# First stage: scores with the sign turned, row minimum as the exponential's bias, norm on ScalarE with scale and bias from GpSimd

**Profile.** One profiled execution on the slowest core, in us unless ns is written; L12 is line 12 of the kernel. 1 busy time (PEld: TensorE's weight loads), 2 busy tenths in 40 slices (PEclk: granted clock), 3 DMA queues, 4 the chain that ended last, 5 costly groups with the idle time before them and its releaser, 6 DMA issues.

```text
span 2323.7 us, 44759 instructions
## 1 busy us (share of the span) xinstructions
PE 2261.1 (97%) x15900; PEld 2099.4 (90%) x15900; DVE 2080.2 (90%) x4844; ACT 1676.5 (72%) x2682; POOL 1170.9 (50%) x1319
## 2 busy tenths in 40 slices
PE   8999999997899999999999999999999999999997
PEld 7988888886799999999999999999999999999996
DVE  5998999999889999999999999999998999999875
ACT  3444443433688888888888888988888878788784
POOL 3556566555244544544435445445444565654532
PEclk9999999999999999999999999999999999999999
DMA  5565555467888888888675666765667657566431
GB/s 166 182 196 169 157 162 157 123 182 222 223 213 191 232 221 210 234 211 209 176 244 163 195 189 188 211 178 168 196 187 231 173 164 218 162 193 176 127 108 46
DMA packets 282816, 427.01 MB, mean 184 GB/s; under 512 B 89376, under 2 KB 183264, under 8 KB 282592
## 3 DMA queue, kind: packets, MB, share of 16 engines
q1 hardware_dynamic: 254944, 323.47, 45.0%
q0 software_dynamic: 27648, 100.68, 19.0%
HBM read 226.65 MB, written 79.99 MB: 132 GB/s over the span
## 4 chain that ended last, share of the span: by engine, by line
PE 71%; ACT 10%; DVE 7%; POOL 6%; issue 3%; DMA 1%; DVEq 0%; SPq 0%; POOLq 0%; ACTq 0%
PE PT L1962 6%; PE Y L1971 6%; PE PT L1958 6%; PE Y L1972 6%; PE Y L1976 6%; PE PT L1959 6%; PE A L1928 6%; PE A L1933 6%; PE A L1929 5%; ACT t L1463 2%; PE A L45 2%; PE A L46 2%; PE A L47 2%; ACT pT_hi L1462 2%; PE Y L734 2%
## 5 line engine op out<-in xcount | busy, mean ns | idle before, releaser
L1509 ACT ACTIVATE g<-PT,b 128x512 f32<-128x512 f32 x384 | 263.7, 687 | 189.9 <-PE PT L1962 188.6
L1928 PE MATMUL A<-x_hi,pT_hi 128*128 128x258 f32 x1536 | 387.6, 285 | 5.3 <-DVE u L1621 5.3
L1971 PE MATMUL Y<-w,g_hi 128*128 128x256 f32 x1536 | 383.2, 283 | 0.0
L1929 PE MATMUL A<-x_lo,pT_hi 128*128 128x256 f32 x1536 | 382.5, 281 | 0.0
L1972 PE MATMUL Y<-w,g_hi 128*128 128x256 f32 x1536 | 379.2, 281 | 0.0
L1609 DVE TENSOR_TENSOR pT_lo<-t,pT_hi 128x512 fp32r<-128x512 f32 x384 | 257.6, 685 | 88.8 <-ACT t L1463 88.3
L1365 POOL DMA_DIRECT2D t<-maskT x192 | 173.5, 965 | 310.4 <-DVE t L1602 306.3
L1691 DVE TENSOR_TENSOR g_lo<-g,g_hi 128x512 fp32r<-128x512 f32 x384 | 263.1, 685 | 55.1 <-ACT g_hi L1512 55.0
L1958 PE MATMUL PT<-h_hi,w 128*128 128x512 f32 x768 | 305.7, 398 | 2.2 <-ACT h L1476 1.2
L1971 PEld LDWEIGHTS Y<-w,g_hi 128*128 128x128 f32 x1536 | 290.8, 189 | 16.3
L1962 PE MATMUL PT<-h_lo,w 128*128 128x512 f32 x768 | 302.7, 394 | 2.1 <-DVE h_lo L1685 2.0
(11 more groups left out here) (196 smaller groups left out, 5992.9 us busy)
## 6 DMA issues: line engine op xcount, KB each, us to landing
t<-maskT POOLq DMA_DIRECT2D x192, 512.0 KB, 5.3
mask<-mask SPq DMA_DIRECT2D x192, 256.0 KB, 4.8
a_adj_t<-in_adj SPq DMA_DIRECT2D x64, 512.0 KB, 4.4
maskT<-turned SPq DMA_DIRECT2D x64, 512.0 KB, 5.1
rrow<-rline SPq DMA_DIRECT2D x96, 256.0 KB, 5.0
x_rows<-rows SPq DMA_DIRECT2D x24, 1024.0 KB, 7.8
mask<-a_mask SPq DMA_DIRECT2D x64, 256.0 KB, 4.7
turned<-maskT SPq DMA_DIRECT2D x32, 512.0 KB, 7.0
```

The source lines that it names most:

```text
L1928: pe.matmul(L.A[:, t, 0:DE], hi, L.x_hi[par][:, j, :], start=(j == 0), stop=False)
L1929: pe.matmul(L.A[:, t, 0:D], hi, L.x_lo[par][:, j, :], start=False, stop=False)
L1971: pe.matmul(L.Y[:, t, :], hi, w2_part(0, f), start=False, stop=False)
```

**Timings so far.**

- time, median of 3 runs (lowest, highest): 2325.41 us (2317.04, 2330.82)
- the profiled execution's own time; its span: 2325.57 us; 2323.7 us
- busy over the span: PE, DVE, ACT, POOL: 97%, 90%, 72%, 50%
- busy in 250 to 400 us: PE, DVE, ACT, POOL: 143.05, 137.96, 60.13, 91.69 of 150 us
- busy in 400 to 550 us: PE, DVE, ACT, POOL: 139.06, 138.63, 56.38, 93.72 of 150 us
- GpSimd's long mask pass (L336), mean of one: 3636 ns

**Computes.**

```python
def _layernorm(x, axis=-1, eps=1e-05):
    m = jnp.mean(x, axis=axis, keepdims=True)
    v = jnp.var(x, axis=axis, keepdims=True)
    return (x - m) / jnp.sqrt(v + eps)

def _L0_gnn_ref(x, adjacency_matrix, W, b, attn):
    h = jnp.einsum('bni,oi->bno', x, W) + b
    ha = jnp.einsum('bmi,ij->bmj', h, attn)
    scores = jnp.einsum('bmj,bnj->bmn', ha, h)
    scores = jnp.where(adjacency_matrix == 0, -jnp.inf, scores)
    attn_weights = jax.nn.softmax(scores, axis=-1)
    x_out = jnp.einsum('bmn,bnd->bmd', attn_weights, h)
    return jax.nn.elu(x_out)

x = _layernorm(x + _L0_gnn_ref(x, adj, W, b, attn))
x = _layernorm(x + _L1_gnn_ref(x, adj, ...))
```

**Patch.** The scores leave TensorE negative: the folded weights `mid` and the column `shift_col` are stored with the sign turned. The mask then is +1e30 where there is no edge, the row reduction takes a minimum (`least`), and the exponential is taken with scale -1 and `least` as its bias; the separate negation goes. GpSimd makes, beside rstd, the negated mean `nm` and the product `nmr`, and ScalarE makes the norm as one Identity pass with that scale and bias, ahead of the ELU's exponential of its slot. VectorE's order changes with it: the projections come after the negative part instead of ahead of it. At the end of the stage two of the later exponentials are called in a slot of their own ahead of the rest. Declarations, the memset of `minus` to -1.0 and the end of the stage on VectorE (its norm calls leave) are left out here.

```diff
--- before.py
+++ after.py
@@ -256,7 +258,7 @@
 
         def store_x1(b, k):
 
-            sp.wait_ge(s_ln, LN * (NT * b + k + 1))
+            sp.wait_ge(s_nx, NT * b + k + 1)
             sp.dma_start(x1_dram[b * NT + k], xo[:, k % 2, :]).then_inc(s_st[k % 2], 16)
 
         sp.dma_start(w_in[:, :, :], W.rearrange("(k p) i -> p k i", p=P)).then_inc(s_w, 16)
...
@@ -341,8 +344,11 @@
             i = k % 2
             pool.wait_ge(s_ln, LN * n + 4)
             pool.tensor_tensor(ve[:, i:i + 1], mv[:, i, 1:2], eps[:, :], ALU.add).then_inc(s_rs, 1)
-            pool.wait_ge(s_rs, 2 * n + 1)
+            pool.tensor_tensor(nm[:, i:i + 1], mv[:, i, 0:1], minus[:, :], ALU.mult).then_inc(s_rs, 1)
+            pool.wait_ge(s_rs, 4 * n + 1)
             pool.tensor_tensor(rstd[:, i:i + 1], ve[:, i:i + 1], half[:, :], ALU.pow).then_inc(s_rs, 1)
+            pool.wait_ge(s_rs, 4 * n + 3)
+            pool.tensor_tensor(nmr[:, i:i + 1], nm[:, i:i + 1], rstd[:, i:i + 1], ALU.mult).then_inc(s_rs, 1)
 
         for k in range(3):
             mask1_tile(0, k, k < 2)
...
@@ -368,10 +374,11 @@
         for k in range(KD):
             act.activation(wT[0][:, k, :], PT[:, k * BANK:k * BANK + D], ACT.Copy).then_inc(s_whi, 1)
 
-        def fold_hi(step, to):
+        def fold_hi(step, to, sign):
 
             act.wait_ge(s_fold, 2 * step + 1)
-            act.activation(to[0][:, :, :], mem.A[:, step, :].rearrange("p (k d) -> p k d", d=D), ACT.Copy).then_inc(s_fhi, 1)
+            act.activation(to[0][:, :, :], mem.A[:, step, :].rearrange("p (k d) -> p k d", d=D), ACT.Copy,
+                           scale=sign).then_inc(s_fhi, 1)
 
         def proj_hi(b, par, p):
             part, c, k = p // (NC * KD), p % (NC * KD) // KD, p % KD
...
@@ -390,8 +397,8 @@
                                ACT.Copy).then_inc(s_phi, 1)
 
         def softmax_exp(b, k):
-            act.wait_ge(s_nm, NT * b + k + 1)
-            act.activation(t[k % 2][:, :], t[k % 2][:, :], ACT.Exp, bias=nmx[:, k % 2:k % 2 + 1]).then_inc(s_p, 1)
+            act.wait_ge(s_t, NT * b + k + 1)
+            act.activation(t[k % 2][:, :], t[k % 2][:, :], ACT.Exp, bias=least[:, k % 2:k % 2 + 1], scale=-1.0).then_inc(s_p, 1)
 
         def transposed_hi(b, k, start):
 
...
@@ -402,14 +409,24 @@
                 gs = slice(g * BANK, (g + 1) * BANK)
                 act.activation(pT[k % 2][0][:, gs], PT[:, gs], ACT.Copy).then_inc(s_thi, 1)
 
+        def norm(b, k, start):
+            n = NT * b + k
+            i = k % 2
+            act.wait_ge(s_rs, 4 * (n + 1))
+            if not start:
+                act.wait_ge(s_st[i], 16 * (NT // 2 * b + k // 2))
+            if n >= 2:
+                act.wait_ge(s_uv, 2 * (n - 1))
+            act.activation(xo[:, i, :], y[:, i, :], ACT.Identity, bias=nmr[:, i:i + 1], scale=rstd[:, i:i + 1]).then_inc(s_nx, 1)
+
         def elu_exp(b, k):
             act.wait_ge(s_neg, NT * b + k + 1)
             act.activation(neg[:, k % 2, :], neg[:, k % 2, :], ACT.Exp).then_inc(s_ex, 1)
 
-        fold_hi(0, awT)
+        fold_hi(0, awT, 1.0)
         for p in range(2):
             proj_hi(0, 0, p)
-        fold_hi(1, mid)
+        fold_hi(1, mid, -1.0)
         for p in range(2, PJ):
             proj_hi(0, 0, p)
         softmax_exp(0, 0)
...
@@ -421,6 +438,8 @@
                 before = (b + (k - 1) // NT, (k - 1) % NT)
                 if not last:
                     proj_hi(b + 1, 1 - par, SLOT_OF[k][0])
+                if not (first and k <= 1):
+                    norm(b + (k - 2) // NT, (k - 2) % NT, first and k <= 3)
                 if not (first and k == 0):
                     elu_exp(*before)
                 if not last:
...
@@ -433,8 +452,11 @@
                 beside(NT * b + k)
 
         batches(emit)
+        norm(B - 1, NT - 2, False)
         beside(NT * B)
         elu_exp(B - 1, NT - 1)
+        beside(NT * B + 1)
+        norm(B - 1, NT - 1, False)
 
     def vector(dve, beside):
         dve.wait_ge(s_id, 2)
...
@@ -452,19 +474,19 @@
             dve.tensor_tensor(wT[1][:, k, :], PT[:, k * BANK:k * BANK + D], wT[0][:, k, :].bitcast(F32),
                               ALU.subtract).then_inc(s_wlo, 1)
 
-        def fold_lo(step, to):
+        def fold_lo(step, to, sign):
 
             dve.wait_ge(s_fhi, step + 1)
-            dve.tensor_tensor(to[1][:, :, :], mem.A[:, step, :].rearrange("p (k d) -> p k d", d=D), to[0][:, :, :].bitcast(F32),
-                              ALU.subtract).then_inc(s_flo, 1)
-
-        def folded_column(step, to, done):
+            dve.scalar_tensor_tensor(to[1][:, :, :], mem.A[:, step, :].rearrange("p (k d) -> p k d", d=D), sign,
+                                     to[0][:, :, :].bitcast(F32), ALU.mult, ALU.subtract).then_inc(s_flo, 1)
+
+        def folded_column(step, to, done, sign):
 
             pair = mem.A[:, 2, 2 * KD * step:2 * KD * (step + 1)].rearrange("p (k i) -> p k i", i=2)
             dve.wait_ge(s_fold, 2 * step + 2)
-            dve.tensor_copy(to[:, :], pair[:, :, 0]).then_inc(s_bias, 1)
+            dve.tensor_scalar(to[:, :], pair[:, :, 0], sign, None, ALU.mult).then_inc(s_bias, 1)
             dve.wait_ge(s_bias, done + 1)
-            dve.tensor_tensor(to[:, :], pair[:, :, 1], to[:, :], ALU.add).then_inc(s_bias, 1)
+            dve.scalar_tensor_tensor(to[:, :], pair[:, :, 1], sign, to[:, :], ALU.mult, ALU.add).then_inc(s_bias, 1)
 
         def proj_lo(b, par, p):
             part, c, k = p // (NC * KD), p % (NC * KD) // KD, p % KD
...
@@ -486,7 +508,7 @@
             dve.wait_ge(s_adj[k % AR], 16 * (NT // AR * b + k // AR + 1))
             if not start:
                 dve.wait_ge(s_t, NT * b + k - 1)
-            dve.tensor_scalar(mask0[:, k % 2, :], adj_t[:, k % AR, :], 0.0, MASKED, ALU.is_equal, ALU.mult)\
+            dve.tensor_scalar(mask0[:, k % 2, :], adj_t[:, k % AR, :], 0.0, -MASKED, ALU.is_equal, ALU.mult)\
                .then_inc(s_mask0, 1)
 
         def masked_scores(b, k, start):
...
@@ -497,10 +519,8 @@
                 wait_alone(dve, s_passed, (s_s, n + 1))
             else:
                 wait_alone(dve, s_passed, (s_s, n + 1), (s_tr, 2 * (n - 1)))
-            dve.tensor_tensor_reduce(out=t[i][:, :], in0=S[i][:, :], in1=mask0[:, i, :], scale=1.0, scalar=LOWEST,
-                                     op0=ALU.add, op1=ALU.max, accum_out=mx[:, i:i + 1]).then_inc(s_t, 1)
-            dve.wait_ge(s_t, n + 1)
-            dve.tensor_scalar(nmx[:, i:i + 1], mx[:, i:i + 1], -1.0, None, ALU.mult).then_inc(s_nm, 1)
+            dve.tensor_tensor_reduce(out=t[i][:, :], in0=S[i][:, :], in1=mask0[:, i, :], scale=1.0, scalar=-LOWEST,
+                                     op0=ALU.add, op1=ALU.min, accum_out=least[:, i:i + 1]).then_inc(s_t, 1)
 
         def transposed_lo(b, k):
             for g in range(2):
...
@@ -529,14 +549,14 @@
                 dve.wait_ge(s_ln, LN * (n - 1) + 2)
             dve.tensor_scalar(neg[:, k % 2, :], z[:, :], 0.0, None, ALU.min).then_inc(s_neg, 1)
 
-        def residual_stats(b, par, k, start):
+        def residual_stats(b, par, k):
 
             n = NT * b + k
             i = k % 2
             if k == 0:
                 dve.wait_ge(s_xr, 16 * (b + 1))
-            if not start:
-                dve.wait_ge(s_ln, LN * n)
+            if n >= 2:
+                dve.wait_ge(s_nx, n - 1)
             dve.wait_ge(s_z, n + 1)
             dve.scalar_tensor_tensor(y[:, i, :], z[:, :], 0.0, xr[:, par, k, :], ALU.max, ALU.add).then_inc(s_ln, 1)
             dve.wait_ge(s_ln, LN * n + 1)
...
@@ -547,40 +567,28 @@
             wait_alone(dve, s_passed, (s_ln, LN * n + 3))
             dve.bn_aggr(mv[:, i, :], stats[:, i, :]).then_inc(s_ln, 1)
 
-        def norm(b, k, start):
-            n = NT * b + k
-            i = k % 2
-            dve.wait_ge(s_rs, 2 * n + 2)
-
-            if not start:
-                dve.wait_ge(s_st[i], 16 * (NT // 2 * b + k // 2))
-            if n >= 2:
-                dve.wait_ge(s_uv, 2 * (n - 1))
-            dve.tensor_scalar(xo[:, i, :], y[:, i, :], mv[:, i, 0:1], rstd[:, i:i + 1], ALU.subtract,
-                              ALU.mult).then_inc(s_ln, 1)
-
         def projections(b, k):
 
             n = NT * b + k
             if n == 0:
                 dve.wait_ge(s_aw, 32)
-            dve.wait_ge(s_ln, LN * (n + 1))
+            dve.wait_ge(s_nx, n + 1)
             for j in range(2):
                 if n >= 1:
                     dve.wait_ge(s_uv, 2 * n - 1 + j)
                 dve.scalar_tensor_tensor(prod[:, j, :], xo[:, k % 2, :], 1.0, aw[:, j, :], ALU.mult, ALU.mult,
                                          accum_out=uv[:, NC * b + k // TC, j, k % TC:k % TC + 1]).then_inc(s_uv, 1)
 
-        fold_lo(0, awT)
-        folded_column(0, through, 2)
+        fold_lo(0, awT, 1.0)
+        folded_column(0, through, 2, 1.0)
         dve.wait_ge(s_bias, 4)
         dve.tensor_copy(through_parts[:, :, 0], through[:, :]).then_inc(s_bias, 1)
         dve.wait_ge(s_bias, 5)
```

(34 more changed lines are left out.)

**Outcome.** The kernel needs nearly the same time, 0.36% less.

| | before | after |
|---|---|---|
| time, median of 11 runs (lowest, highest) | 2321.49 us (2317.04, 2332.6) | 2314.29 us (2311.07, 2317.41) |
| ratio after to before, with 95% interval | | 0.9964 (0.9951 to 0.9976) |
| the profiled execution's own time; its span | 2325.57; 2323.7 us | 2315.47; 2313.6 us |

The change makes the kernel faster: the medians lie 7.2 us apart (0.31%), and the ratio on record gives 0.36%, with an interval of 0.24 to 0.49%. The page after, busy time of each engine (share of the span) and instructions: VectorE lost 24.4 us, ScalarE gained 34.0 us, and TensorE's work is the same.

A forecast was written before the change was run, and what follows sets the result against it. The prediction took VectorE to set the first stage's slot length, with the mask loop staying near 8 us; 0.25 us for each of 62 slots, 16 us, led to 2310 us, range 2296 to 2324 us.

The forecast's parts named there:

- VectorE sets the slot's length: First stage, one slot per tile of 128 query rows: VectorE hardly waits, so its work sets how long each slot takes.
- Of 36 us taken from VectorE TensorE can win about 25: First stage: norm and negation free 0.56 us per tile, 36 us over 64 tiles; TensorE's waits limit the win to 25.
- Exp gets its bias earlier: First stage, the exponential: its bias comes one short instruction earlier; no size in us was given.
- The new steps add 0.8 us to the loop and 1 us leaves it: Mask-to-mask loop: GpSimd, ScalarE and handover add 0.8 us; projection split and negative part, about 1 us, leave; stays near 8.
- The 8.13 us taken for a turn: Loop from one VectorE mask to the next in the kernel before: the prediction's figure for its length, 8.13 us.
- 0.25 us in each of 62 slots, 16 us: First stage: the loop keeps part of the gain, counted as 0.25 us for each of 62 slots, 16 us.
- Slower if the chain holds ScalarE's queue: First stage: longer GpSimd and ScalarE chain delays the exponentials a quarter microsecond per tile, about 2341 us; slower had chance 0.12.

**Why the gain is as small as it is, and where the prediction stood.**

The forecast was 2310 us, 15 less than the 2325.41 known then; measured were 2314.29, 7.2 less than the 2321.49 of the kernel before. The stated range, 2296 to 2324 us, holds the measured time, but it holds the kernel before as well, so that this says little. The direction and the loop were foreseen; the gain came out at about half.

**Main cause.** In most of the slots with one projection, which are every second, the time from one mask instruction of VectorE to the next was not set by the length of VectorE's queue but by a loop: the mask instruction releases GpSimd's 3.63 us mask pass, behind it GpSimd makes the norm's factors, the norm and the two products follow, and then VectorE comes to the next mask. The change shortened this loop from 7.84 to 7.64 us only. Two runs that differ in the loop alone show it: with GpSimd's pass cut in two and the factors made between the halves, the turn fell to 6.89 us at its shortest and the kernel to 0.9934 of before; with the same two halves in a row, so that the factors came late again, the turn was 7.97 us and the ratio 0.9979; the change itself has 0.9964. These two kernels have the same instructions and differ by about 10 us.

The loop does not hold every slot. With the halves in a row it was longer than before (7.97 against 7.84 us), and the kernel was still faster by 0.21%: the masks of the two-projection slots stood 8.79 us apart on average instead of 9.16. And with the factors between the halves the one-projection slots fell from 7.90 to 7.47 us, while the two-projection slots rose from 8.89 to 9.06; TensorE was then busy for 148.55 of 150 us between 250 and 400 us.

**"VectorE sets the slot's length": half right.** It was right against TensorE: a third of the products of the values left out of the kernel before, about 61 us of TensorE's work (8 x 64 matmuls, 0.12 us from start to start), left the time where it was (ratio 1.0014, 0.9997 to 1.0031). It was wrong in taking the queue for the limit everywhere. In 25 of the one-projection slots VectorE waited 0.17 us for rstd, GpSimd's factor for the norm, a small wait that is easily read as none; but it means that the loop came last there, and that time taken from VectorE's queue alone is worth nothing there.

**"Of 36 us taken from VectorE TensorE can win about 25": a bound, and too loose.** Even the 36 us were less in the queue, where an instruction starts before the last one is done: in the trace before, the norm, 409 ns long, held its follower back by 0.33 us, the negation, 154 ns long, by 0.08, together 26 us over 64 tiles. The two waits of TensorE that the bound began from fell by 7.6 us together, the one for the low part of a transposed input from 8.6 to 2.9 and the one before the small transposes from 8.2 to 6.3.

**"Exp gets its bias earlier": worth nothing that can be seen.** With the sign turned and the negation gone alone, the ratio was 1.0007 (0.9991 to 1.0023); with the norm on ScalarE alone it was 0.9976 (0.9963 to 0.9988), as much as the whole change within the intervals. Behind the masked scores the residual pass y starts earlier without the negation, but ends no earlier: it is held until 1.31 to 1.32 us after GpSimd's pass has begun. Forty of these passes, from 250 to 650 us, took 24.5 us before and 28.1 after.

**"The new steps add 0.8 us to the loop and 1 us leaves it": right in mechanism, and in the difference.** From the end of GpSimd's pass to its last factor it is 1.19 us instead of 0.91, so the two new instructions add 0.28 us where 0.52 were counted. From that factor to the next VectorE instruction it is 0.67 instead of 0.37 us; the pass on ScalarE takes 599 ns, 594 were expected. That is 0.58 us more, and the projection's and the negative part's 0.60 and 0.20 us are out: 0.22 us less, and the turn lost 0.20. That the difference of 0.2 us was met is partly luck, since both terms were about 0.2 us too large. The 8.13 us taken for a turn were one of the longer ones; the shortest take 7.84.

**"0.25 us in each of 62 slots, 16 us": the mis-sized term.** Averaged over 26 pairs of slots of the two traces, the distance of the masks fell from 8.02 to 7.90 us in the one-projection slots and from 9.16 to 8.89 us in the two-projection slots. So the term should have been 0.12 us in half of the slots, where the loop mostly binds, and 0.27 in the others: 12 us, near the 11.2 us by which the stage shrank in the two traces. Over all runs 7.2 us arrived, 0.24 to 0.49%. In the two-projection slots VectorE now also waits more for the high parts that ScalarE makes of TensorE's products (for one kind 10.5 us instead of 3.9 over the stage, 7.2 of it in these slots). With a third of TensorE's value products left out of both kernels, the change was worth 15.8 us, and the two-projection slots fell by 0.38 us instead of 0.27, near the 0.41 that had left VectorE's queue. And 32 us more off VectorE's queue, by shorter products, brought only about 11.

**"Slower if the chain holds ScalarE's queue": did not come.** ScalarE waits 49.8 us for the factors, but it waited 143.1 us for the negative part at this place before, and that is down to 17.5: it was idle there anyhow.

What stays open is what sets the length of the two-projection slots: TensorE's work has a share in it, as the lightened kernels show, but no run took it apart from the held pass y and from the loop. Nor was y tried with its hold gone and the loop short in other ways than cutting the pass.

**What to carry to other kernels.**

Before time is taken from a busy engine, follow one of its regularly recurring instructions around to its next turn over the other engines: if that way is about as long as the engine's own queue, relief of the queue is worth only the difference. A wait of 0.17 us that recurs in nearly every second tile, as here, can be the sign of it. The way out is then to reorder on the off-path engine (here the factors ahead of half of a 3.6 us pass, which took the ratio from 0.9964 to 0.9934, nearly as much again as the change itself).

**What the runs showed of the hardware.**

The pass y, which reads two tiles from SBUF on VectorE, is held when it begins within about 0.9 us after the start of GpSimd's mask pass: it takes 0.64 to 1.10 us instead of 0.42 and ends 1.31 to 1.32 us after that start, in some 30 tiles each of before and after (for one of them, before, the pass starts at 373.08 us and y runs from 373.58 for 0.82 us, to 374.40). With passes of half the width it ends 0.88 to 0.90 us after the start. So the hold lasts about 0.90 us of a pass of 3.63, and 0.47 of one of 1.93 (1.32 and 0.89 less y's own 0.42), the first quarter as the profile shows GpSimd's spans; y's in the later part of a pass take 0.42 us.

The Trainium skill, in "SBUF — State Buffer", section "Who interferes with whom", says that a VectorE instruction with two SBUF inputs contends with a GpSimd instruction that reads SBUF. In the section "SBUF: two separate sides" of the same page, the Trainium skill says that whichever of the two starts first has the shared ports for the whole instruction and blocks the other fully. The trace agrees on the first point; on the second the measurement differs, a quarter of GpSimd's pass as the profile shows it, and the measurement decides here.
